# Weights issued by ScalarE, an own norm group for tiles 2 and 3, no filler products at the start

## The edit

At the start of the window attention: ScalarE issues the four weight loads itself and runs one small Copy; SP loads X in three parts; the fillers go; k of tile 0 is projected into bank 6; tile 0 is normalised before the weights are copied; tiles 2 and 3 form their own norm group; the counts of the others move forward; the four `wo` products go from VectorE to ScalarE; GpSimd makes one mask instead of two. In step 34 the transpose of tile 6 goes behind the products. In the first steps of the cross attention weight splits change places.

```diff
-WARM_UP = 7
+        KEY_BANK = [sh.PS[:, 6, :], PJ]
+        LOADS = {"x": ((0, FIRST), (FIRST, 2 * FIRST), (2 * FIRST, TT)), "ctx": ((0, FIRST), (FIRST, TT))}
 # SP
-                for i, w in enumerate(("Wq", "Wk", "Wv", "Wo")):
-                    sp.dma_start(wrow[:, i, :], d["L0_" + w]).then_inc(S["loaded"], 16)
-                    sp.dma_start(brow[i:i + 1, :], ...).then_inc(S["loaded"], 16)
+                for i, w in enumerate("qkvo"):
+                    sp.dma_start(brow[i:i + 1, :], ...).then_inc(S["loaded"], 16)
                 load(sh.CTX, "ctx", ctx_loaded, *LOADS["ctx"][0])
+                load(sh.X, "x", x_loaded, *LOADS["x"][1])
...
+                load(sh.X, "x", x_loaded, *LOADS["x"][2])
+                load(sh.CTX, "ctx", ctx_loaded, *LOADS["ctx"][1])
 # TensorE
-                for _ in range(WARM_UP):
-                    nc.tensor.matmul(PJ, wT[:, 0, :], ...)
-                stay_busy(nc, sh.PS[:, 0, :], ident, sh.X[:, 0, :], 1)
-                    nc.tensor.matmul(PJ, wT[:, which, :], ctx, ...)
+                    nc.tensor.matmul(KEY_BANK[t > 0], wT[:, which, :], ctx, ...)
                         if q == 0:
-                            if t >= 0:
+                            if t == 0:
+                                pe.wait_ge(S["q_biased"], 1)
+                            if t >= 1:
                                 pe.wait_ge(S["k_ready"], t + 1)
...
                         if q == 1:
-                            if t < 0:
-                                stay_busy(nc, sh.PS[:, 0, 0:256], ident, sh.X[:, 0, 0:256], 1)
-                            pe.wait_ge(S["q_biased"], t + 2)
+                            if t >= 0:
+                                pe.wait_ge(S["q_biased"], t + 2)
                             project_context(t + 1, 1, S["k_mm"])
-                            if t < 0:
-                                stay_busy(nc, sh.PS[:, 0, :], ident, sh.X[:, 0, :], 1)
...
-                    if q == 2 and live(t - 2, TT - 1):
+                    if q == 2 and live(t - 2, TT - 1) and n < UNITS:
...
+                    if n >= UNITS and q == 2 and live(t - 2, TT - 1):
+                        pe.wait_ge(norm.low_done, t - 1)
+                        norm.transpose(pe, t - 2, u // 4, PJ)
 # VectorE
-                statistics(1, range(FIRST))
+                statistics(range(FIRST))
+                vec.wait_ge(S["rstd"], 1)
+                normalise(0, 0)
...
-                normalise(0, 0)
                 normalise(1, 1)
+                statistics(range(FIRST, 2 * FIRST))
                 vec.wait_ge(S["q_biased"], 1)
-                for h in range(3, 6):
+                for h in range(3, 7):
...
-                for h in range(HH):
-                    last = nc.vector.tensor_scalar(wo[:, h, :], wT[:, 3, :], hh4[:, h:h + 1], None, ALU.mult)
-                last.then_inc(S["wo_ready"], 1)
+                later_counts((4, 5))
...
+                        if t == 2:
+                            vec.wait_ge(S["rstd"], 3)
-                    if n in range(3):
-                        later_counts((2 * n + 2, 2 * n + 3))
+                    if n == 0:
+                        later_counts((6, 7))
+                    if n == 1:
+                        vec.wait_ge(S["rstd"], 2)
+                        normalise(2, slot)
                     if n == 2:
                         later_variances()
-                    if n == 3:
-                        vec.wait_ge(S["rstd"], 2)
-                        normalise(2, slot)
 # GpSimd
+                inverse_deviations(2, range(FIRST, 2 * FIRST))
                 gp.wait_ge(S["q_biased"], 1)
-                for h in range(6, WH):
+                for h in range(7, WH):
...
-                        inverse_deviations(2, range(FIRST, TT))
+                        inverse_deviations(3, range(2 * FIRST, TT))
 # ScalarE
+                for i, w in enumerate(("Wq", "Wk", "Wv", "Wo")):
+                    act.dma_start(wrow[:, i, :], d["L0_" + w]).then_inc(S["loaded"], 16)
+                act.wait_ge(S["power_set"], 1)
+                nc.scalar.activation(su[:, 0, 0:TT], sh.inverse_root[:], ACT.Copy)
...
+                for h in range(HH):
+                    last = nc.scalar.activation(wo[:, h, :], wT[:, 3, :], ACT.Copy, scale=hh4[:, h:h + 1])
+                last.then_inc(S["wo_ready"], 1)
 # cross attention, ScalarE, end of a step
-                    elif not past and n == 1:
-                        weights_high(0, 0, 0)
-                        weights_high(1, 1, 0)
-                    else:
+                    elif not past and n in (2, 3):
+                        for k in range(2 * n - 4, 2 * n - 2):
+                            weights_high(k, k, 0)
+                    elif past or n != 1:
                         weights_high(n, u, g)
 # cross attention, GpSimd: behind rows.root
+                    if not past and n == 1:
+                        first_wo_low(range(2, EC))
...
-                    if past or n not in range(2):
+                    if past or n not in range(4):
                         weights_low(n, u, g)
...
-                    if not past and n == 0:
-                        first_wo_low(range(2, EC))
-                    if not past and n == 1:
-                        weights_low(0, 0, 0)
-                        weights_low(1, 1, 0)
+                    if not past and n in (2, 3):
+                        for k in range(2 * n - 4, 2 * n - 2):
+                            weights_low(k, k, 0)
```

More of the change, by code:

```diff
@@ L340, in context_due @@
             return range(first, first + 2) if 0 <= first < TT else ()
-        x_loaded, ctx_loaded = ([part for a, b in LOADS for part in [sem(f"wa_{x}{a}")] * (b - a)] for x in ("x", "ctx"))
+        x_loaded, ctx_loaded = ([part for a, b in LOADS[x] for part in [sem(f"wa_{x}{a}")] * (b - a)] for x in ("x", "ctx"))
         names = ("const_loaded loaded zeroed padded ct_tr ct_hi ct_lo w_tr w_ready wo_ready stats aggr veps power_set rstd normed "
@@ L353, in load @@
                                  ).then_inc(done[a], 16)
-                load(sh.X, "x", x_loaded, *LOADS[0])
+                load(sh.X, "x", x_loaded, *LOADS["x"][0])
                 sp.dma_start(sh.const[:], d["consts"][:, :C_BASE]).then_inc(S["const_loaded"], 16)
-                for i, w in enumerate(("Wq", "Wk", "Wv", "Wo")):
-                    sp.dma_start(wrow[:, i, :], d["L0_" + w]).then_inc(S["loaded"], 16)
-                    sp.dma_start(brow[i:i + 1, :], d["L0_b" + w[1]].rearrange("(a c) -> a c", a=1)).then_inc(S["loaded"], 16)
-                load(sh.CTX, "ctx", ctx_loaded, *LOADS[0])
+                for i, w in enumerate("qkvo"):
+                    sp.dma_start(brow[i:i + 1, :], d["L0_b" + w].rearrange("(a c) -> a c", a=1)).then_inc(S["loaded"], 16)
+                load(sh.CTX, "ctx", ctx_loaded, *LOADS["ctx"][0])
+                load(sh.X, "x", x_loaded, *LOADS["x"][1])
                 sp.wait_ge(S["bv_zeroed"], 1)
@@ L364, in _ @@
                                  ).then_inc(S["bv_loaded"], 16)
-                load(sh.X, "x", x_loaded, *LOADS[1])
-                load(sh.CTX, "ctx", ctx_loaded, *LOADS[1])
+                load(sh.X, "x", x_loaded, *LOADS["x"][2])
+                load(sh.CTX, "ctx", ctx_loaded, *LOADS["ctx"][1])
                 sp.wait_ge(S["zeroed"], 2)
@@ L380, in _ @@
                 pe.wait_ge(S["zeroed"], 1)
-                for _ in range(WARM_UP):
-                    nc.tensor.matmul(PJ, wT[:, 0, :], wT[:].rearrange("p a b -> p (a b)"), start=True, stop=True)
                 pe.wait_ge(S["const_loaded"], 16)
@@ L398, in project_context @@
                     ctx = sh.CTX[:, bass.ds(t, 1), :].rearrange("p a e -> p (a e)")
-                    nc.tensor.matmul(PJ, wT[:, which, :], ctx, start=True, stop=True).then_inc(done, 1)
+                    nc.tensor.matmul(KEY_BANK[t > 0], wT[:, which, :], ctx, start=True, stop=True).then_inc(done, 1)
                 def step(n, u, t):
@@ L519, in _, with statistics, normalise @@
             def _(vec):
-                def statistics(k, tiles):
+                def statistics(tiles):
                     norm_stats(nc, vec, sh.X, tiles, stats, mv, veps, S["stats"], S["aggr"], S["veps"], x_loaded)
-                    vec.wait_ge(S["rstd"], k)
-                statistics(1, range(FIRST))
+                def normalise(t, slot):
+                    if not isinstance(t, int) or t >= 2:
+                        vec.wait_ge(S["q_mm"], t - 1)
+                    one = bass.ds(t, 1)
+                    nc.vector.tensor_scalar(xn[:, slot:slot + 1, :], sh.X[:, one, :], mv[:, one, 0], rstd[:, one],
+                                            ALU.subtract, ALU.mult).then_inc(S["normed"], 1)
+                statistics(range(FIRST))
+                vec.wait_ge(S["rstd"], 1)
+                normalise(0, 0)
                 vec.wait_ge(S["const_loaded"], 16)
@@ L532, in _ @@
                 vec.wait_ge(S["w_ready"], 1)
```

(18 more changed lines are left out.)

3 lines of the change are left out of this document (1 added, 2 removed).

## The program it belongs to

```python
x = x + window_attention(layernorm(x), ctx)   # 8 heads over 64 channels, windows of 16 keys along 512
x = x + gated_ffn(layernorm(x))               # 512 -> 1376 -> 512, silu(gate) * up
x = x + cross_attention(layernorm(x), ctx)    # 32 query heads, 8 key/value heads of 128, rotary, mask
x = x + routed_ffn(layernorm(x))              # top 2 of 8 experts, 512 -> 512
```

## The kernel as it stood

| | us |
|---|---|
| median of 3 runs (1125.22 to 1128.35) | 1128.04 |
| the profiled execution | 1132.8 |
| its span, first to last instruction | 1131.0 |
| PE busy | 1037.8 (92%) |
| DVE busy | 658.2 (58%) |
| POOL busy | 516.2 (46%) |
| ACT busy | 343.7 (30%) |
| mean granted TensorE clock | 0.962 |

### Profiler output for the unedited kernel

The page is one execution under the profiler, slowest core; times in us unless marked ns, Lnnn a source line. Parts: engine busy times, 40 slices in busy tenths (PEclk is TensorE's granted clock), DMA queues, the critical chain, the costliest instruction groups (busy, mean ns, idle before and its releaser), DMA issues. The chain is left out here.

```text
span 1131.0 us, 23724 instructions
## 1 busy us (share of the span) xinstructions
PE 1037.8 (92%) x9042; PEld 860.1 (76%) x9042; DVE 658.2 (58%) x1355; ACT 343.7 (30%) x812; POOL 516.2 (46%) x595
## 2 busy tenths in 40 slices
PE   7799988999999889999999999999999999746993
PEld 3576767888887778888888888888888888634782
DVE  4899973554444665655665565555666566741324
ACT  2566643222222332222222222222222221211331
POOL 3556531522222454445454454544544442247745
PEclk9899999999999889999999999999999999877997
DMA  7100006736350020111101110111110100036768
GB/s 237 23 4 4 4 3 177 252 149 238 135 199 24 29 75 29 47 29 55 31 29 48 29 48 28 29 49 36 41 36 28 29 10 1 1 146 209 248 203 263
DMA packets 51805, 92.05 MB, mean 81 GB/s; under 512 B 10748, under 2 KB 24316, under 8 KB 51260
## 3 DMA queue, kind: packets, MB, share of 16 engines
q1 hardware_dynamic: 42108, 69.13, 19.0%
q10 hardware_dynamic: 6624, 12.06, 3.1%
q0 software_dynamic: 2976, 9.44, 2.5%
HBM read 77.25 MB, written 36.18 MB: 100 GB/s over the span
## 5 line engine op out<-in xcount | busy, mean ns | idle before, releaser
L121 PE MATMUL PS<-NTh,W 128*128 128x256 f32 (+2 forms) x688 | 217.2, 316 | 0.1
L122 PE MATMUL PS<-NTl,W 128*128 128x256 f32 (+2 forms) x688 | 214.3, 311 | 0.0
L123 PE MATMUL PS<-NTh,W 128*128 128x256 f32 (+2 forms) x688 | 214.2, 311 | 0.0
L122 PEld LDWEIGHTS PS<-NTl,W 128*128 128x128 f32 (+1 forms) x688 | 131.8, 192 | 6.9
L123 PEld LDWEIGHTS PS<-NTh,W 128*128 128x128 f32 (+1 forms) x688 | 129.6, 188 | 8.4
L121 PEld LDWEIGHTS PS<-NTh,W 128*128 128x128 f32 (+1 forms) x688 | 130.0, 189 | 7.5 <-issue 0.4
L1525 POOL TENSOR_TENSOR W<-ca_raw,W 128x512 fp32r<-128x512 f32 x64 | 82.6, 1292 | 109.3 <-ACT W L1372 109.3
L1463 DVE TENSOR_REDUCE ca_su<-room 128x4 f32<-128x256 f32 x64 | 26.9, 420 | 154.3 <-ACT room L1397 154.3
L1492 DVE TENSOR_TENSOR room<-PS,ca_sinT 64x512 f32<-64x512 f32 (+1 forms) x192 | 115.1, 599 | 2.6
L121 PE MATMUL PS<-W,ca_aTh 128*128 128x512 f32 x256 | 106.8, 417 | 3.2 <-DVE X L1480 3.1
L122 PE MATMUL PS<-W,ca_aTh 128*128 128x512 f32 x256 | 101.3, 396 | 0.0
(11 more groups left out here) (255 smaller groups left out, 2331.2 us busy)
## 6 DMA issues: line engine op xcount, KB each, us to landing
ca_raw<-in_L_Wq SPq DMA_DIRECT2D x32, 256.0 KB, 2.8
ca_raw<-in_L_Wo SPq DMA_DIRECT2D x32, 256.0 KB, 2.6
rf_raw<-in_experts SPq DMA_DIRECT2D x28, 256.0 KB, 3.6
room<-slots ACTq DMA_DIRECT2D x23, 256.0 KB, 3.3
outs<-room ACTq DMA_DIRECT2D x23, 256.0 KB, 3.5
outs<-blank SPq DMA_DIRECT2D x11, 512.0 KB, 9.3
room<-in_L_Wg SPq DMA_DIRECT2D x10, 256.0 KB, 2.6
room<-in_L_Wu SPq DMA_DIRECT2D x10, 256.0 KB, 2.9
```

Of the source, the lines that this page charges most:

```text
L121: nc.tensor.matmul(out, l_hi, r_hi, start=first, stop=False)
L122: nc.tensor.matmul(out, l_hi, r_lo, start=False, stop=False)
L123: return nc.tensor.matmul(out, l_lo, r_hi, start=False, stop=last)
```

## Forecast, written ahead of the run

TensorE was taken to bound both attentions, with holes at the start, step 34 and the first cross attention steps. 2.9 + 2.6 + 1.4 + 2.8 = 9.7 us, giving a median of 1118.3, range 1112.5 to 1124.6.

## Timing with the edit

Run time went down by 1.1%.

| | before | changed | ratio, 95% interval |
|---|---|---|---|
| beside the prediction, 4 executions each: median us (lowest to highest) | 1127.26 (1125.22 to 1128.35) | 1114.03 (1113.53 to 1118.25) | 0.9893 (0.9864 to 0.9922) |
| measured once more among the experiments | 1127.77 | 1115.81 (1111.70 to 1116.56) | 0.9882 (0.9860 to 0.9903) |

The changed kernel is faster by 12 to 13 us, 1.1%. Forecast were 9.7 us, a time of 1118.3, and a range of 1112.5 to 1124.6. In the profiled execution its span is 1112.6 and PE is busy 1020.8 (92%), DVE 658.8 (59%), ACT 344.9 (31%), POOL 515.0 (46%), at a mean granted clock of 0.973. The spans differ by 18.4, more than the medians, because the profiled execution before was 5.5 above the median of its kernel and that after 0.3. In what follows "half rate" is a granted TensorE clock of 0.5, 1.2 instead of 2.4 GHz.

The account below looks back on a forecast made before the run.

Parts of the forecast that it names:

- part 1: Start of the window attention to the first scores: scores at 19.2 instead of 22.1, 2.9 us won, bounds 0.7 and 5.5.
- Part 2: Window attention, steps 0 to 5: earlier counts, normalisation and root; step 4 scores at 34.5 instead of 40.37; 2.6 us won.
- Part 3: Step 34 of the window attention: output projection and products fill TensorE's wait for normalised tile 6; 1.4 us won.
- Part 4: Cross attention, steps 0 to 4: waits 2.4 us less, clock 1.4 more, delayed probabilities cost 1.0; net 2.8 us won.
- (a): Kernel start: four weight DMAs on ScalarE's queue, last bias issued 2.2 us earlier, first transposes at 8.3; bounds 0 and 3.0.
- (b): Kernel start: fillers lie inside the weights' wait, removal frees nothing; cold array costs the transposes 1.2 us, done at 11.2.
- (c): Before the first scores: copies take 1.07 with no normalisation after them, q projection at 12.4 instead of 14.12.
- (e): Before the first scores: k, in its own bank, projected right behind q at half rate, 2.05 us, to 16.5.
- (d): Before the first scores: table loaded in the idle start, 1.28 us off the path; q biased at 15.2 instead of 18.25.
- Half the gain: Whole kernel: 4 to 7 us, 1122, if X's transfer sets the weights' landing or VectorE and GpSimd's splits intervene; chance 0.22.
- More, 13 or over,: Whole kernel: both cross attention clock stretches go and the weights land 3.0 us earlier, 1114; chance 0.09.
- The slower one: Weight transposes into the steady steps: without fillers the array stays at half rate, about 1138; chance 0.05.

## Looking back

### Why the prediction was right, point by point

| part | charged | ahead in the trace | undone, in the timing | undone, in the trace |
|---|---|---|---|---|
| 1, to the first scores | 2.9 | 5.4 | -0.9 fillers, 1.9 queue | 1.3 and 0.6 |
| 2, steps 0 to 5 | 2.6 | 4.7 | 4.9 | 4.5 |
| 3, step 34 | 1.4 | 2.2 | 3.4 | 2.8 |
| 4, cross attention | 2.8 | 3.6 | 3.6 | 2.5 at the first addition to X, 0.1 at the last |

The sign held in all four parts; the mechanism held in parts 2 and 3, in part 1 without its terms (a) and (b), and in part 4 at its start. The sum was 2 to 3.5 us too small. The marks of parts 1 to 3 add up: 5.4 + 4.7 + 2.2 less 0.8 given back in the steady steps is 11.5 at the gated FFN. Part 4 over all traces: from the last addition of the gated FFN to the first of the cross attention the three with the old order take 52.0 to 53.1, the eleven with the new 49.5 to 50.8, 2.5 less in the mean; up to the last addition it is 609.3 to 611.9 against 608.2 to 609.7, 1.5 less in the mean, and the two ranges touch. 11.5 and 1.5 are 13.0, against 12 to 13 measured.

In part 1 only the fillers, the queue and the Copy were undone. The normalisation ahead of the copies, k's own bank, the `wo` products' move and the new share of the masks were not, and stand on the timeline alone.

**(a) and (b), the mis-sized terms of part 1.** The prediction kept "the 5.1 us from that issue to the first transpose" and called the fillers' removal free. The 5.1 were not a transfer. They were the fillers, busy until 10.53. Without them the old order of loads is ready in 1.5, and the new one in 3.5 at 6.39. So the removal gave 3.6 at the transposes and the moved loads 0.6, where 0 and 2.2 stood. The half rate was charged at 1.2, and at the copies it is 0.9 (transposes to copies 2.82 instead of 1.90); the later projection was at half rate in both, as said.

**(c) and (e)** held: q projection 1.13 behind the copies (1.2 forecast), k right behind it. **(d)** held in size, 1.4 won from q projection to q bias, of which the `wo` products' move had 1.0 without the Copy. The first scores came at 17.14 and not 19.2, 1.9 of it from the transposes. The bounds of part 1 don't follow from its terms: (a) at nothing and the transposes at half rate leave 0.2 and not 0.7, (a) at 3.0 and k at the full rate make 4.6 and not 5.5, and the 5.4 measured lies above that.

**Part 2** was charged 2.6 and gave 4.7. Counted from the first scores, step 4 was to stand 15.3 later and stood 13.6. Of the 1.7, 0.9 is GpSimd's root for tiles 4 to 7 starting 8.7 after the first scores instead of 9.6, and 0.7 the value products and mask bank of step 4, charged at half rate and run at full. Step 5 followed 3.1 behind step 4 and not 3.9, and 0.4 goes off, since the forecast took the first scores of before at the mask bank (22.1) and the table here at 22.51. The kernel with the group undone shows the chain that the 4.7 came from: row, projection, value products.

**Part 3** was priced rightly if the array stays at full rate: 1.5 of the 2.8 undone is wait. **Part 4**: against the kernel with the order undone TensorE's idle time up to the first addition fell by 1.5, where 2.4 less 1.0 was forecast, and the clock gave 1.0 where 1.4 was: 2.5 for 2.8. The single waits fell otherwise than charged. Those for rows went from 4.1 to 2.6 and not by 2.4, because VectorE's normalisations ran beside the splits (2.00 for 1.16); the probabilities cost 0.8 of the 1.0. And "I take microseconds won at the front of a stage as kept to the end" did not hold here: of 2.5 won at the first addition 0.1 to 1.5 is left at the last, and no run shows where the rest goes.

**The rivals.** Half the gain and only noise are out: the intervals reach down to 8.8 and 10.9 us. *More, 13 or over,* is not told apart from the forecast by the time, since the two measurements gave 13.2 and 12.0; of its mechanism both clock stretches of the cross attention are gone in the traces of the changed kernel, though only the second is tied to the new order, and the moved loads gave 0.6 and not 3.0. A second table load did not come: the window attention has one, at 3.30. The slower one, an array that stays at half rate without fillers, did not come: from 17.14 on score groups take 0.67, and from 44 to 150 the clock is 1.00. The kernel before without fillers is 2 us slower, but whether by half rate is open: its trace is even with the kernel before at the gated FFN. The Trainium skill, "TensorE: Matmul & The Clock Gate", section "What's actually happening", has the idle array at half rate; the trace agrees in the durations, with 1.08 for the transposes at 6.39, the first work of the array, for 0.68, and 2.04 for the projection at 10.34. By runs, the full rate that the fillers buy saves about what they cost.

**Not settled.** Stretches at a lower clock after a stage's first wait fall differently in each execution of one kernel (160 to 166: 1.00, 1.00 in the two traces of the changed kernel, 0.72 and 0.76 in those of two variants; behind the first wait of the cross attention from 0.75 to 1.00 with either order). From the last addition to X of the cross attention to the last of the final ones it took 137.7 before, 135.5 and 137.9 in the two traces of the changed kernel, and 132.4 to 137.9 over all fourteen traces. One kernel's executions spread over some 5 us, and which of these stretches belong to an edit could not be told.

### What to carry to other kernels

An instruction without an idle bracket waits for its own engine: before a delay is put down to a transfer, look at what the waiting engine did up to that moment. Fillers that keep TensorE at full rate are queued work as well; where operands can land early, as here, they cost about what they gave. Stretches of two kernels are compared over the same work, not over the same microseconds: from 380 to 430 the clock seemed to rise from 0.86 to 1.00, over the same work it rose from 0.87 to 0.93. Work moved between engines should be judged by the row that waits last at the next mark, since a half-rate stretch cost nothing in step 3 and more than 1 us in step 34. And a win at the front of a stage is read again at its end.

### What was not expected of the hardware

- A 64-column row of biases issued last on SP at 5.38 was usable at 6.86; issued at 2.88, with the weights on a second issuing engine, at 6.39.
- A table load waits with the instruction that it stands ahead of: at 16.27, 13.69 or 10.15 by what that instruction waits for, and at 3.30 right behind ScalarE's own issues; always 1.28 long.
- Two normalisations (128x512, fp32) on VectorE took 1.16 alone and 2.00 beside GpSimd's splits; two masks 0.87 and 1.67.
- The clock column of the profile reads 1.00 before its first drop even where products take twice their time: 2.04 for 1.12 at 10.34.
